# Expert passes on 7 tiles of 128 rows in the last stage, with the returned values loaded from another queue

**Profiler page.** The page is one execution under the profiler, slowest core; times in us unless marked ns, Lnnn a source line. Parts: engine busy times, 40 slices in busy tenths (PEclk is TensorE's granted clock), DMA queues, the critical chain, the costliest instruction groups (busy, mean ns, idle before and its releaser), DMA issues. The chain is left out here.

```text
span 2814.3 us, 48289 instructions
## 1 busy us (share of the span) xinstructions
PE 2584.0 (92%) x18264; PEld 1841.8 (65%) x18268; DVE 1898.8 (67%) x3366; ACT 1080.5 (38%) x2605; POOL 553.1 (20%) x602
## 2 busy tenths in 40 slices
PE   7999999999999699998899999998788999878898
PEld 5856855855865488886555555655487788556664
DVE  6376376376467577774578877777558889867774
ACT  3443434334335233332334444443355655302221
POOL 0110100001012100000045554455223333200000
PEclk9999999999999899998899999998899999989998
DMA  8011010101113845556275666544250010544521
GB/s 325 2 38 58 3 59 23 38 25 58 37 47 82 278 115 140 157 149 220 103 246 165 180 172 172 161 127 118 63 201 9 24 47 24 141 142 169 176 98 33
DMA packets 155491, 311.31 MB, mean 111 GB/s; under 512 B 84112, under 2 KB 107312, under 8 KB 145768
## 3 DMA queue, kind: packets, MB, share of 16 engines
q1 hardware_dynamic: 128952, 232.78, 25.8%
q0 software_dynamic: 20384, 60.82, 7.3%
q10 hardware_dynamic: 5936, 14.75, 1.8%
HBM read 249.53 MB, written 42.52 MB: 104 GB/s over the span
## 5 line engine op out<-in xcount | busy, mean ns | idle before, releaser
L1765 DVE TENSOR_REDUCE latent_nmax<-bank 112x1 f32<-112x487 f32 x128 | 85.0, 665 | 242.9 <-PE bank L1568 236.5
L1460 POOL TENSOR_SCALAR latent_probs<-latent_probs,latent_rsum 112x487 f32<-112x487 f32 x128 | 89.0, 709 | 786.0 <-DVE latent_rsum L1770 786.0
L2197 POOL TENSOR_SCALAR grouped_probs<-grouped_probs,grouped_rsum 112x375 f32<-112x375 f32 x256 | 169.8, 682 | 280.5 <-DVE grouped_rsum L2253 280.4
L2464 PE MATMUL bank<-ffn_qT,gather_whole 128*128 128x128 bf16 x3584 | 207.0, 220 | 16.7 <-ACT ffn_us L2587 6.7
L2464 PEld LDWEIGHTS bank<-ffn_qT,gather_whole 128*128 128x128 fp8e4 x3584 | 203.0, 98 | 21.6 <-issue 20.3
L2647 POOL TENSOR_TENSOR ffn_h<-ffn_sl,ffn_us 128x512 f32<-128x512 f32 x56 | 126.8, 2265 | 278.6 <-ACTq L2590 278.6
L2144 ACT ACTIVATE grouped_probs<-bank,grouped_nmax 112x375 f32<-112x375 f32 x256 | 143.3, 572 | 76.0 <-DVE grouped_nmax L2249 76.0
L2249 DVE TENSOR_REDUCE grouped_nmax<-bank 112x1 f32<-112x375 f32 x256 | 122.3, 540 | 73.4 <-PE bank L2055 71.1
L2947 PEld LDWEIGHTS bank<-gather_part,points_onehot 123*128 123x128 bf16 x3072 | 109.2, 101 | 60.9 <-DVE points_onehot L3095 30.8
L2064 PEld LDWEIGHTS bank<-const_ident,grouped_probs 112*125 112x125 f32 x768 | 105.4, 196 | 66.4 <-DVE grouped_probsT L2261 28.8
L2191 POOL TENSOR_SCALAR grouped_raw<-grouped_raw,grouped_rscale 128x1024 f32<-128x1024 f32 x96 | 119.9, 1270 | 144.7 <-DVEq L2227 144.5
(11 more groups left out here) (435 smaller groups left out, 5561.7 us busy)
## 6 DMA issues: line engine op xcount, KB each, us to landing
grouped_raw<-L_weights SPq DMA_DIRECT2D x24, 2048.0 KB, 8.9
points_spread<-numbers SPq DMA_DIRECT2D x16, 912.0 KB
codes<-grouped_flip SPq DMA_DIRECT2D x24, 512.0 KB, 2.6
front_cT<-ctxT SPq DMA_DIRECT2D x8, 1500.0 KB, 6.8
plain_ctxT<-ctxT POOLq DMA_DIRECT2D x8, 1500.0 KB, 22.2
plain_ctx<-ctx POOLq DMA_DIRECT2D x8, 1500.0 KB, 23.5
grouped_ctx<-ctxT SPq DMA_DIRECT2D x8, 1500.0 KB, 6.8
gather_whole<-numbers SPq DMA_DIRECT2D x12, 912.0 KB
```

Source lines behind the costliest of these rows:

```text
L2197: pool.tensor_scalar(pr[:, g % 2, j, :], pr[:, g % 2, j, :], rsum[:, g % 2, j:j + 1], 1.0, ALU.mult, ALU.mult)\
L2464: mm = pe.matmul(ahead.tile(t)[:, i * P:(i + 1) * P], wgu[:, u0 + f // 4, c:c + 2 * P - 1:2], qT[:, k, :], start=(k == 0), stop=(k == KC - 1))
```

**Timings so far.**

- median of 3: 2812.06 us (2811.74 to 2821.43)
- profiled execution: 2815.97 us, its span 2814.3 us
- mean granted clock of TensorE over the span: 0.962
- TensorE, weight loads, VectorE, ScalarE, GpSimd busy over the span: 92%, 65%, 67%, 38%, 20%
- last stage: about 2480 to 2814 us of the span
- issues of the store of `flat`, batches 0 to 7: 2503.9, 2538.1, 2580.2, 2617.8, 2655.6, 2693.1, 2729.4, 2762.7 us

**Computes.**

```python
x = x + jnp.tanh(g_xattn[3]) * _L3_xattn_ref(ctx_4096, _layernorm(x, axis=-1), ...)
x = x + jnp.tanh(g_ffn[3]) * _L3_ffn_ref(_layernorm(x, axis=-1), ...)

def _L3_ffn_ref(inputs, gate_w, lora_A, lora_B):       # 8 experts, top 2, rank 64
    x = inputs.reshape(-1, inputs.shape[-1])
    gate_probs = jax.nn.softmax(x @ gate_w.T, axis=-1)
    weights, sel = jax.lax.top_k(gate_probs, TOP_K)
    weights = weights / jnp.sum(weights, axis=-1, keepdims=True)
    w_full = jnp.zeros((T, N_EXPERTS)).at[jnp.arange(T)[:, None], sel].add(weights)
    for e in range(N_EXPERTS):
        out = out + w_full[:, e:e + 1] * (x @ lora_A[e].T @ lora_B[e].T)
    return out
```

**Change tried.** The last 16 rows of each tile are filled with rows of batch 0: tiles 1 to 7 hold 112 rows of their own batch and 16 rows of batch 0, copied in after batch 0 has its returned values. Batch 0 has no pass of its own, so there are 7 passes of 128 rows in place of 8 of 112. GpSimd's queue moves the 7 blocks of 16 rows in and stores six of them, SyncE's queue the last. The passes start at 16(m+1)+10, before 16(m+1)+12. The load of the returned values goes from ScalarE's queue, at k = 5, to SyncE's queue, behind the four loads of the batch two later; its use goes from k = 9 to k = 7 (batch 0 stays at k = 11). ScalarE waits for the store of two batches before it rewrites `flat`. The code of each step is otherwise the same with 112 rows replaced by 128.

```diff
-    ROUNDS = U + 12 + 22
+    ROUNDS = U + 10 + 22
...
-        rest_x, z = s_.sb("x", [Q, B - 1, D]), s_.sb("z", [Q, 2, NA * CH])
-        x = [early.sb["x0"][:]] + [rest_x[:, b, :] for b in range(B - 1)]
+        rest_x, z = s_.sb("x", [P, B - 1, D]), s_.sb("z", [Q, 2, NA * CH])
+        x = [early.sb["x0"][:]] + [rest_x[0:Q, b, :] for b in range(B - 1)]
+        full = [None] + [rest_x[:, b, :] for b in range(B - 1)]
...
-        zm, zT = s_.sb("zm", [Q, D]), s_.sb("zT", [P, KC, Q])
-        prob, best, w8, hit = (s_.sb(n, [Q, NE]) for n in ("prob", "best", "w8", "hit"))
-        place, placef, number = s_.sb("place", [Q, 8], U32), s_.sb("placef", [Q, 8]), s_.sb("number", [Q, NE])
-        nmax, both = s_.sb("nmax", [Q, 1]), s_.sb("both", [Q, 1])
-        h, hT = s_.sb("h", [Q, RE]), s_.sb("hT", [P, RE // P, Q])
+        zm, zT = s_.sb("zm", [P, D]), s_.sb("zT", [P, KC, P])
+        prob, best, w8, hit = (s_.sb(n, [P, NE]) for n in ("prob", "best", "w8", "hit"))
...
         def steps(u):
 
-            return [(m, t) for m in range(B) for t in range(22)
-                    if u == ((30, 30, 31, 31, 32)[t] if m == 0 and t < 5 else 16 * (m + 1) + 12 + t)]
+            return [(m, t) for m in range(1, B) for t in range(22) if u == 16 * (m + 1) + 10 + t]
 
         def returns(u):
 
-            return [m for m in range(B) if u == 16 * (m + 1) + (11 if m == 0 else 9)]
-
-        order, nth = [], {}
+            return [m for m in range(B) if u == 16 * (m + 1) + (11 if m == 0 else 7)]
...
+        def back_load(eng, b):
+            eng.wait_ge(flat_stored, 16 * b + 16)
+            eng.dma_start(back[:, b % 2].rearrange("p t f -> p (t f)"),
+                          flat_dram[b % 2].rearrange("a c -> (a c)").rearrange("(p c) -> p c", p=P)).then_inc(back_loaded[b % 2], 16)
+
+        def store_first(eng, m, stored):
+            eng.dma_start(x_out[0][(P - Q) * (m - 1):(P - Q) * m], full[m][Q:P]).then_inc(stored, 16)
+
         @block.sync
         def _(sp):
             sp.wait_ge(x_loaded[2], 16)
...
                     if b >= 2:
                         sp.wait_ge(onehot_ready, (b - 2) * K + 4 * (c + 1))
                     gather.load_spread(sp, b, c, spread_loaded[b % 2][c], spread[b % 2])
+                if b >= 2:
+                    back_load(sp, b - 2)
+            back_load(sp, B - 2)
+            back_load(sp, B - 1)
+            sp.wait_ge(x_done, B - 1)
+            store_first(sp, B - 1, x_stored)
...
+            pool.wait_ge(first_done, 1)
+            for m in range(1, B):
+                pool.dma_start(full[m][Q:P], x[0][(P - Q) * (m - 1):(P - Q) * m]).then_inc(rows_moved, 16)
+            for m in range(1, B - 1):
+                pool.wait_ge(x_done, m)
+                store_first(pool, m, rows_stored)
+            pool.wait_ge(rows_stored, 16 * (B - 2))
...
-                    mm = pe.matmul(turns.tile(t)[0:Q, 0:n], lhsT[:, k, :], w(k), start=(k == 0), stop=(k == lhsT.shape[1] - 1))
+                    mm = pe.matmul(turns.tile(t)[0:P, 0:n], lhsT[:, k, :], w(k), start=(k == 0), stop=(k == lhsT.shape[1] - 1))
...
+                if i % 4 == 0 and i >= 8:
+                    act.wait_ge(flat_stored, 16 * (i // 4 - 1))
...
-            def back_load(b):
-                act.wait_ge(flat_stored, 16 * b + 16)
-                act.dma_start(back[:, b % 2].rearrange("p t f -> p (t f)"),
-                              flat_dram[b % 2].rearrange("a c -> (a c)").rearrange("(p c) -> p c", p=P)).then_inc(back_loaded[b % 2], 16)
...
+                    act.wait_ge(wide_shift_ready, m)
+                    act.activation(zm[:], full[m], ACT.Identity, bias=wide_shift[:, i, :], scale=wide.rstd[:, i, :]).then_inc(zm_ready, 1)
...
-                if k == 5 and 1 <= b <= B:
-                    back_load(b - 1)
...
-                dve.drain()
+                if b == 0:
+                    dve.drain().then_inc(first_done, 1)
+                else:
+                    dve.drain()
...
-                    statistics(m, i)
+                    if m == 1:
+                        dve.wait_ge(rows_moved, 16 * (B - 1))
+                    wide.statistics(dve, full[m], i)
```

More of the change, by code:

```diff
@@ L2847, in gather_experts @@
         s_.sems += [*gather.first_loaded, gather.weights_loaded]
-        rest_x, z = s_.sb("x", [Q, B - 1, D]), s_.sb("z", [Q, 2, NA * CH])
-        x = [early.sb["x0"][:]] + [rest_x[:, b, :] for b in range(B - 1)]
+        rest_x, z = s_.sb("x", [P, B - 1, D]), s_.sb("z", [Q, 2, NA * CH])
+        x = [early.sb["x0"][:]] + [rest_x[0:Q, b, :] for b in range(B - 1)]
+        full = [None] + [rest_x[:, b, :] for b in range(B - 1)]
         consts = early.sb["consts"]
         count = consts[:, 8:9]
-        norm = Norm(s_, 4)
-        shift = s_.sb("shift", [Q, 4, 1])
+        norm, wide = Norm(s_, 2), Norm(s_, 2, P, "wide")
+        shift, wide_shift = s_.sb("shift", [Q, 2, 1]), s_.sb("wide_shift", [P, 2, 1])
         wsel, part = gather.wsel, gather.part
@@ L2860, in gather_experts @@
         gT, aT, bT = early.sb["gT"], gather.aT, gather.bT
-        zm, zT = s_.sb("zm", [Q, D]), s_.sb("zT", [P, KC, Q])
-        prob, best, w8, hit = (s_.sb(n, [Q, NE]) for n in ("prob", "best", "w8", "hit"))
-        place, placef, number = s_.sb("place", [Q, 8], U32), s_.sb("placef", [Q, 8]), s_.sb("number", [Q, NE])
-        nmax, both = s_.sb("nmax", [Q, 1]), s_.sb("both", [Q, 1])
-        h, hT = s_.sb("h", [Q, RE]), s_.sb("hT", [P, RE // P, Q])
+        zm, zT = s_.sb("zm", [P, D]), s_.sb("zT", [P, KC, P])
+        prob, best, w8, hit = (s_.sb(n, [P, NE]) for n in ("prob", "best", "w8", "hit"))
+        place, placef, number = s_.sb("place", [P, 8], U32), s_.sb("placef", [P, 8]), s_.sb("number", [P, NE])
+        nmax, both = s_.sb("nmax", [P, 1]), s_.sb("both", [P, 1])
+        h, hT = s_.sb("h", [P, RE]), s_.sb("hT", [P, RE // P, P])
         numbered = s_.sem("numbered")
@@ L2875, in gather_experts @@
             s_.sem(n) for n in ("zm_ready", "zT_ready", "max_ready", "prob_ready", "h_ready", "hT_ready", "x_done"))
+        wide_shift_ready, first_done, rows_moved, rows_stored = (s_.sem(n) for n in ("wide_shift_ready", "first_done", "rows_moved", "rows_stored"))
         def steps(u):
-            return [(m, t) for m in range(B) for t in range(22)
-                    if u == ((30, 30, 31, 31, 32)[t] if m == 0 and t < 5 else 16 * (m + 1) + 12 + t)]
+            return [(m, t) for m in range(1, B) for t in range(22) if u == 16 * (m + 1) + 10 + t]
         def returns(u):
-            return [m for m in range(B) if u == 16 * (m + 1) + (11 if m == 0 else 9)]
-        order, nth = [], {}
+            return [m for m in range(B) if u == 16 * (m + 1) + (11 if m == 0 else 7)]
+        order = []
         for u in range(ROUNDS):
@@ L2896, in gather_experts @@
                 order.append((("table", b + 1), 6))
-            if k == 2 and b + 1 < B:
-                nth["points", b + 1] = len(nth)
             for m, t in steps(u):
-                if t == 0:
-                    nth["experts", m] = len(nth)
                 if t == 5:
@@ L2978, in experts @@
                 if t == 5:
-                    if m == 0:
+                    if m == 1:
                         pe.wait_ge(early.loaded["gT"], 16)
                         pe.wait_ge(gather.weights_loaded, 32)
-                    pe.wait_ge(zm_ready, m + 1)
-                    turn_rows(pe, C, turns, zm, "zT", m, 0)
+                    pe.wait_ge(zm_ready, m)
+                    turn_rows(pe, C, turns, zm, "zT", m, 0, rows=P)
                 if t == 7:
-                    pe.wait_ge(zT_ready, m + 1)
+                    pe.wait_ge(zT_ready, m)
                     part_of(("gate", m), zT, lambda k: gT[:, k, :], list(range(KC)), NE)
@@ L2989, in experts @@
                 if t == 13:
-                    pe.wait_ge(h_ready, m + 1)
-                    turn_rows(pe, C, turns, h, "hT", m, 0, n=1)
+                    pe.wait_ge(h_ready, m)
+                    turn_rows(pe, C, turns, h, "hT", m, 0, n=1, rows=P)
                 if t == 15:
-                    pe.wait_ge(hT_ready, m + 1)
+                    pe.wait_ge(hT_ready, m)
                 if 15 <= t < 19:
@@ L3024, in turned @@
                     act.dma_start(flat_dram[b % 2], flat[:, b % 2].rearrange("a n k -> a (n k)")).then_inc(flat_stored, 16)
-            def back_load(b):
-                act.wait_ge(flat_stored, 16 * b + 16)
-                act.dma_start(back[:, b % 2].rearrange("p t f -> p (t f)"),
-                              flat_dram[b % 2].rearrange("a c -> (a c)").rearrange("(p c) -> p c", p=P)).then_inc(back_loaded[b % 2], 16)
-            def scaled(out, src, i, n, ready):
-                act.wait_ge(shift_ready, n + 1)
-                act.activation(out, src, ACT.Identity, bias=shift[:, i, :], scale=norm.rstd[:, i, :]).then_inc(ready, 1)
             def experts(m, t):
-                i, n = 2 + m % 2, nth["experts", m]
+                i = m % 2
                 if t == 0:
```

(58 more changed lines are left out.)

**Estimate beforehand.** TensorE was taken to bind in the middle of the last stage. The terms -9 (batch 2), +3 (batch 3), -4 (batch 1) and -2 (end) sum to -12, so 2800 us, range 2791 to 2810.

**Outcome.** Change in run time: +0.72%.

The changed kernel is slower: 2836.52 us, median of 12 runs (2824.18 to 2844.61), against 2813.23 us (2807.18 to 2822.46) for the kernel before. The ratio estimated from all runs is 1.0072, with a 95% interval of 1.0058 to 1.0086 (the two medians alone give 1.0083). The profiled execution spans 2836.1 us, 21.8 us more than the one before.

The account below looks back on a forecast made before the run.

Parts of the forecast that it names:

- The step that failed: Batch 1: without batch 0's early pass steps and with the load issued once the store landed, -4 us.
- The way to the other side: Batches 2 to 7: load behind SyncE's spread loads lands late at k = 7, 4 us each, 2824 us; slower: 0.07.
- Batch 2 without its pass: Batch 2 of the last stage: without a pass it looks like batch 1, about 33 us in place of 42.1, -9 us.
- Batch 3 takes over the first pass at a slow clock: Batch 3: batch 1's pass now meets the slow clock there, from 37.6 towards 42.1 us, taken as +3 us.
- A wider pass costs what a narrow one does: Passes on TensorE: same columns streamed, only the weights side grows from 112 to 128, so assumed no extra cost.
- The end: End of the stage: batch 6's gate no longer waits 1.8 us behind the last copy of `flat`, -2 us.
- the sooner return: Batches 3 to 7: values asked for two rounds sooner but also loaded sooner, counted as even.

**Why the prediction was wrong.**

The forecast was 2800 us, 12 us less than before, in a range of 2791 to 2810 us. Measured were 2836.52 us against 2813.23 us for the kernel before, a ratio of 1.0072.

**The main cause.** The change moved the load of the returned values from ScalarE's queue, which carries only moves of 448 KB, to SyncE's queue, behind the spread loads: the numbers for VectorE's one-hot matrices, four loads of 984 KB per batch. When batch 0's values are to be loaded, SyncE's queue still holds some 4.1 MB, four of those (8.06 MB issued, 3.94 MB moved), and the load takes 35.3 us from issue to landing in place of 9.3. TensorE waits 31.2 us for them (3.6 before) and 16.8 us for those of batch 1 (3.6 before). With this one move made in the kernel before (and ScalarE's wait for the store that goes with it), the wait for batch 0 was 30.8 us and the ratio 1.0058, against 1.0072 for the whole change; with the changed kernel's load taken off that queue and given to GpSimd's, the wait was 2.7 us and the ratio 1.001. With the load kept in SyncE's queue but ahead of four spread loads, the wait was 4.1 us, so it is the order in the queue and not the queue's own speed. The second wait is not the queue's alone: with the queue changed and the use left at k = 9 there was none, with the use at k = 7 and GpSimd's queue it was 7.2 us, and with both it is 16.8 us.

**The step that failed: "the load is issued once the store has landed rather than at k = 5. That should remove most of the 3.6 us wait", -4 us for batch 1.** Batch 1 went from 34.2 to 60.8 us. The step equated issuing with landing and put no price on the landing. Where the forecast did price one, for batch 2, it took 8.8 us, the median on ScalarE's queue, which carries only moves of 448 KB, for a queue that carries four 984 KB loads per batch. Not even the issue was sooner: it came 9.1 us after the issue of the store (2500.60 to 2509.66), 7.4 us before the change. And without the queue the 4 us were not there either: with the loads on GpSimd's queue batch 1 took 34.1 us, with a wait of 2.7 us left in it.

**The way to the other side** had the right mechanism, a load landing late behind the spread loads, but as six waits of 4 us from batch 2 on, at a small chance. The runs show two long waits in the first two returns and none after. The backlog is made at the start of the stage, where eight spread loads are issued in 31 us. The two long waits then drain it, as the time of a single issue of a spread load shows (min/median/max in ns, about 2570 to 2660 us; before first, then after):

```profile
L298 SPq DMA_DIRECT2D gather_whole<-numbers x11: 259/3331/7283, 2569.1 to 2646.8; - x11
...
L298 SPq DMA_DIRECT2D gather_whole<-numbers x8: 258/323/328, 2589.2 to 2660.0; - x8
```

In the kernel before, where TensorE hardly waits, SyncE still takes up to 7.3 us for one issue; in the changed kernel it takes 0.33 us at most. So I read the median landing of 3.4 us as that of a queue that the waits had emptied.

**Batch 2 without its pass, forecast 33 us, -9.** In the changed kernel it took 46.6 us, with a 16.8 us wait in it. With only the seven passes of 128 rows, the old queue and the old rounds, it took 36.4 us, -5.7. The pass did come off TensorE (36.3 to 24.1 us busy), but VectorE then waited 8.5 us in three places for the spread loads, against one wait of 0.8 us in the whole stage before. The estimate took batch 1 as the model of a batch without a pass and did not ask whether loads of four times 984 KB can follow at that pace.

**Batch 3 takes over the first pass at a slow clock, +3.** It was +1.3 in the changed kernel, and -0.3 (37.3 us at a clock of 0.99) with only the wide passes.

**A wider pass costs what a narrow one does.** This held: 16 matmuls of the second product took 7.12 us with 112 rows and 7.13 us with 128.

**The end, -2 us.** It was -8.0 us, 51.6 to 43.6. With the passes two rounds sooner this stretch took 43.5 to 43.6 us in all three kernels that had them (whichever way the values were loaded), and 51.3 us with wide tiles and the old rounds. TensorE goes from its last matmuls into the gate without the 1.8 us idle. The first product (16 matmuls in each of the two passes that are left) then runs at the fast rate, as these rows show; before first, then after:

```profile
2767.13 9.43 PE L2973 MATMUL bank<-gather_whole,points_zT 128*112 128x512 f32 x16
...
2790.29 9.80 PE L2973 MATMUL bank<-gather_whole,points_zT 128*112 128x512 f32 x16
```

```profile
2793.62 7.11 PE L2991 MATMUL bank<-gather_whole,points_zT 128*128 128x512 f32 x16
...
2814.23 7.11 PE L2991 MATMUL bank<-gather_whole,points_zT 128*128 128x512 f32 x16
```

The granted clock of the stretch is 0.97 in place of 0.85, that is, less of it is at the lower of the two levels (1.2 and 2.4 GHz). That is worth 5.0 us in the two first products alone ((9.43 + 9.80) - 2 x 7.11). The forecast counted the idle time and put nothing for the clock. That the idle time sets the clock back is not shown: with only the queue changed, the same 1.8 us idle stood ahead of the gate, and the two first products took 8.59 and 7.10 us, the stretch 47.8 us.

**Even without the queue the forecast was too large.** The seven wide passes alone gave a ratio of 0.9987 (0.9967 to 1.0007), which is not told from no change, and with the two rounds and GpSimd's queue as well it was 1.001 (0.999 to 1.0029). What stays open is why that last kernel loses again the 8 us that it gains at the end. The forecast had counted the sooner return as even; in that kernel's one profile batches 4 and 5 took 44.1 and 41.8 us against 37.8 and 37.5 before, after a wait of 6.0 us for returned values and at a clock of 0.92. No run isolated that.

The Trainium skill, page "DMA: Bandwidth & Descriptors", section "Queues, rings and completion order", says that on each DMA engine the descriptors of a ring are consumed in ring order, SyncE and ScalarE having one ring each per engine; by that rule each engine's part of the load waits for what that engine has ahead of it, and the waits of 31.2 us behind the spread loads and of 4.1 us ahead of them agree. The 80 of 128 packets that moved by 2520 us and the 48 that moved from 2538 us on are in keeping with it, though no run here shows the engines one by one. Its section "Issuing engines are not separate DMA queues" says that issuing from several engines "will only save the time on the sequencer it takes to initiate the DMA". Here the measurement decides otherwise for a single urgent load: it landed after 9.3 us from one queue and after 35.3 us from the other.

**What to carry to other kernels.**

A small load that something waits for does not belong behind bulk loads in one queue: its landing time is that of the backlog, and the median over a stage hides it (3.4 us here, with one load at 35.3 us), all the more as the long wait itself empties the queue for the later ones. Before moving a load, look at what the new queue holds at that moment, in the DMA view of a short window, and price the load by that. And when work is taken off a batch, ask which loads must then arrive faster: here 12.2 us of TensorE's work came off a batch and only 5.7 us off its time.

**What the runs showed of the hardware that was not expected.**

- With only SyncE's queue at work, on spread loads, the 16 DMA engines were 39% busy and moved 146 GB/s. That is not the most one queue can do: it stood at 66.2% in the 4 us in which the first 80 packets of the returned values moved beside them. Of the waiting load five eighths so moved at once, and three eighths came 18 us later, behind the spread loads; why it is split so was not measured. In the kernel before, the same load on ScalarE's queue landed in 9.3 us while SyncE's queue went on (2510 to 2521 us, SyncE's and ScalarE's queue; 1.37 MB are 125 GB/s):

```profile
q1 hardware_dynamic: 188, 1.37, 35.9%
q10 hardware_dynamic: 150, 0.47, 14.0%
```

- The issue itself took 7.58 us on SyncE for the load of batch 0, with some 4.1 MB still to move in its queue, against 0.34 us for that of batch 1, with some 0.9 MB (12.55 MB issued by then, 11.62 MB moved).
- A wait of 31 us in batch 1 was partly given back: with the queue changed alone, batch 1 lost 26.5 us and the whole kernel 13 to 16 us. Of what came back, 6.3 us lie in batches 2 and 3, and 3.8 us at the end, whose cause is open.
